# Seven state-gate products moved behind the drain of the first edge sweep, with their copies and one joint store

### What does this kernel compute?

```python
x = x + graph0(layernorm(x), basis, w_comp, bias, src, dst, edge_type_8)
x = x + ffn0(layernorm(x))
h = layernorm(x)                              # the state; 25 blocks
msg = h[src] + relvectors[edge_type_16]
red = segment_sum(msg, dst)                   # second edge sweep, gathers rows of h
gi, gh = red @ w_ih.T + b_ih, h @ w_hh.T + b_hh
n = tanh(i_n + r * h_n)                       # h_n = h @ w_hh[512:768].T (+ bias)
x = x + (1 - z) * n + z * h
x = x + ffn1(layernorm(x))
```

### Which lines change?

For blocks 18 to 24 the product, the copy and the store leave their turns of the drain. Behind the last turn TensorE makes all seven products in a row, into halves of four PSUM banks that the drain has left free; ScalarE copies them two blocks at a time into the buffer of `basis`, no longer needed there; and SyncE stores the seven blocks to `gh_table` with one DMA of 896 KB. The second sweep's wait on `gh_table` counts 18 single stores and this one. In turns 25 and 26 the signal of the aggregate is now given right after the aggregate's own matmuls and not after the product.

```diff
@@ -767,6 +767,11 @@
 
     AG, TR, L1A, L1B, L2, L3 = 2, 3, 4, 5, 6, 7
     GSTEPS = 14
+    LATE = range(NIT - 7, NB)
+    late_home = [(bank, slice(h * D, (h + 1) * D)) for bank in (AG, L1A, L1B, L2) for h in range(2)][0:len(LATE)]
+
+    def timely(i):
+        return not (isinstance(i, int) and i >= NIT)
     loads = [
         (m.basis, io["basis"].rearrange("(r p) d -> p r d", p=P)),
         (m.bias0[0:1, :], io["gnn_bias"].rearrange("(o d) -> o d", o=1)),
@@ -797,7 +802,7 @@
                 sp.wait_ge(norm2, ready.reg)
                 sp.dma_start(io["h_table"][at(i - 7), :], m.hn2).then_inc(stored, 16)
                 ready.up()
-            if out and not first(i, 8):
+            if out and not first(i, 8) and not (isinstance(i, int) and i > NIT):
                 sp.wait_ge(gh_out, ghr.reg)
                 sp.dma_start(io["gh_table"][at(i - 8), :], m.ghs).then_inc(gh_stored, 16)
                 ghr.up()
@@ -811,8 +816,9 @@
             if sweep and not last_sweep(i):
                 s.indices(sp, i + 1, halves=1 if isinstance(i, int) and i == NIT - 2 else 2)
         turns(sp, turn, 6, tail=2)
-        sp.wait_ge(gh_out, NB)
-        sp.dma_start(io["gh_table"][at(NB - 1), :], m.ghs).then_inc(gh_stored, 16)
+        sp.wait_ge(gh_out, LATE[0] + 4)
+        sp.dma_start(io["gh_table"][LATE[0] * P:NP, :].rearrange("(b p) d -> p b d", p=P), m.basis[:, 0:len(LATE), :]
+                     ).then_inc(gh_stored, 16)
 
     def gpsimd(g):
 
@@ -856,11 +862,7 @@
             if alone:
                 mm.then_inc(agg_half, 1)
 
-        def candidate(i, agg):
-            if not agg:
-                pe.wait_ge(x_agg, NB)
-                pe.wait_ge(gh_out, ghfree.reg)
-                ghfree.up()
+        def candidate(i):
             if isinstance(i, int) and i == 7:
                 pe.wait_ge(whn_in, 16)
             pe.wait_ge(in_hT, t2free.reg)
@@ -868,7 +870,7 @@
                 for f in range(2):
                     mm = pe.matmul(m.ps[:, AG, D + c * P:D + (c + 1) * P], m.whn[:, f, c * P:(c + 1) * P],
                                    m.hT[:, f, at(i - 7)], start=(f == 0), stop=(f == 1))
-            mm.then_inc(agg_half if agg else gh_task, 1)
+            mm.then_inc(agg_half, 1)
 
         def turn(i, stages):
             sweep, agg, norm_1, ffn, mix, norm_2, out = stages
@@ -891,7 +893,7 @@
                 if not first(i, 3):
                     pe.wait_ge(x_agg, agfree.reg)
                     agfree.up()
-                if out and not first(i, 8):
+                if out and not first(i, 8) and timely(i):
                     pe.wait_ge(gh_out, ghfree.reg)
                     ghfree.up()
                 aggregate(0)
@@ -940,9 +942,9 @@
             if sweep and not last_sweep(i):
                 s.sums(pe, 2)
             if agg:
-                aggregate(1, alone=not out)
-            if out:
-                candidate(i, agg)
+                aggregate(1, alone=not (out and timely(i)))
+            if out and timely(i):
+                candidate(i)
             if mix:
                 pe.wait_ge(weighted, wgt.reg)
                 wgt.up()
@@ -967,13 +969,26 @@
                                        m.a1[:, 2 + x, :], start=True, stop=True)
                 mm.then_inc(l2_task, 1)
         turns(pe, turn, 6, tail=1)
+        pe.wait_ge(x_agg, NB)
+        pe.wait_ge(gh_out, LATE[0])
+        pe.wait_ge(wt_done, NB)
+        pe.wait_ge(a2_done, NB)
+        pe.wait_ge(in_hT, NB)
+        for j, b in enumerate(LATE):
+            bank, cols = late_home[j]
+            for c in range(2):
+                for f in range(2):
+                    mm = pe.matmul(m.ps[:, bank, cols.start + c * P:cols.start + (c + 1) * P], m.whn[:, f, c * P:(c + 1) * P],
+                                   m.hT[:, f, at(b)], start=(f == 0), stop=(f == 1))
+            if j % 2 or b == NB - 1:
+                mm.then_inc(gh_task, 1)
 
     def scalar(act):
-        (wt, covered, sfree, t1, t2, ttfree, l1, a1free, lg, e2, l2, a2free, wtfree, gha, ghl, ghf) = (
+        (wt, covered, sfree, t1, t2, ttfree, l1, a1free, lg, e2, l2, a2free, wtfree, gha, ghf) = (
             Level(act, "f_a" + n, k) for n, k in (
                 ("wt", 1), ("covered", s.adds * (2 + 2 * PG)), ("sfree", 1), ("t1", 1), ("t2", 1), ("ttfree", 2),
                 ("l1", 1), ("a1free", 1), ("lg", 2), ("e2", 6), ("l2", 1), ("a2free", 1), ("wtfree", 1),
-                ("gha", 6), ("ghl", 1), ("ghf", 16)))
+                ("gha", 6), ("ghf", 16)))
         s.count_walk(act, covered)
         act.wait_ge(loaded, 16 * len(loads))
         act.wait_ge(setup, 2)
@@ -1036,13 +1051,9 @@
             if isinstance(i, int) and NIT + 2 <= i < NIT + 5:
                 act.activation(m.acc1[:, i - NIT - 2, :], m.zeros[:, 0:1].broadcast_to([P, ACCW1]), ACT.Copy
                                ).then_inc(m.acc_cleared, 1)
-            if out:
-                if agg:
-                    act.wait_ge(x_agg, gha.reg)
-                    gha.up()
-                else:
-                    act.wait_ge(gh_task, ghl.reg)
-                    ghl.up()
+            if out and timely(i):
+                act.wait_ge(x_agg, gha.reg)
+                gha.up()
                 if not first(i, 8):
                     act.wait_ge(gh_stored, ghf.reg)
                     ghf.up(16)
@@ -1057,6 +1068,11 @@
                     ins = act.activation(m.a2[:, k, :], m.ps[:, L2, k * P:(k + 1) * P], ACT.Relu, bias=m.b2[:, k:k + 1])
                 ins.then_inc(a2_done, 1)
         turns(act, turn, 6, tail=1)
+        for j in range(0, len(LATE), 2):
+            n = min(2, len(LATE) - j)
+            act.wait_ge(gh_task, j // 2 + 1)
+            act.activation(m.basis[:, j:j + n, :], m.ps[:, late_home[j][0], 0:n * D].rearrange("p (b d) -> p b d", b=n),
+                           ACT.Copy).then_inc(gh_out, 1)
 
     def vector(v):
         (rs, n1free, n2free, st, lg, gs, e1, e2, wtfree, spr, a2in, ag, l3, xa_done, xm_done, sl) = (Level(v, "f_v" + n, k) for n, k in (
@@ -1249,7 +1265,7 @@
     def at(b):
         return bass.ds(b * P, P)
     def sync(sp):
-        sp.wait_ge(m.gh_stored, 16 * NB)
+        sp.wait_ge(m.gh_stored, 16 * (NIT - 6))
         s.walk_sync(sp)
         row_ready, used = Level(sp, "c_row_ready", 2), Level(sp, "c_used", 1)
 
```

### What did one profiled run look like?

How to read it: one execution, slowest core, us unless ns; L and a number is a source line. 1 busy time by engine, 2 the same in 40 slices (tenths; PEclk the granted TensorE clock), 3 DMA queues, 4 the chain that set the end, 5 groups by cost and what they waited for, 6 DMA issues and landing times.

```text
span 1381.2 us, 28276 instructions
## 1 busy us (share of the span) xinstructions
PE 1211.1 (88%) x8404; PEld 1060.6 (77%) x8404; DVE 644.4 (47%) x2591; ACT 359.7 (26%) x979; POOL 849.2 (61%) x884
## 2 busy tenths in 40 slices
PE   4377898898988999978899999999999998479996
PEld 4246677777777777757789999999999997468885
DVE  6334556555555556451245545545545544422221
ACT  8001223222222223350013322322322324212221
POOL 2677777777777775017777777777777750014442
PEclk9557999999999899985679999999999999869998
DMA  7422222222222221133334444444444431575552
GB/s 250 133 54 52 52 55 69 68 59 65 67 58 66 67 61 52 41 113 96 107 104 143 134 145 144 131 145 144 131 145 146 130 114 46 177 253 183 184 183 84
DMA packets 94029, 153.65 MB, mean 111 GB/s; under 512 B 33377, under 2 KB 64556, under 8 KB 93840
## 3 DMA queue, kind: packets, MB, share of 16 engines
q0 software_dynamic: 37504, 102.29, 25.5%
q1 hardware_dynamic: 56464, 50.61, 11.4%
HBM read 123.66 MB, written 28.77 MB: 110 GB/s over the span
## 4 chain that ended last, share of the span: by engine, by line
PE 55%; POOL 22%; issue 11%; DMA 4%; DVE 3%; ACT 1%; SPq 1%; DVEq 0%; POOLq 0%; ACTq 0%
POOL work L519 17%; PE ps L553 10%; PE ps L1762 8%; PE ps L1385 6%; POOL region L519 5%; PE ps L1361 3%; PE ps L1364 3%; PE ps L1328 3%; PE ps L852 3%; DMA work<-g_table,src_now 2%; PE ps L1748 2%; PE ps L926 2%; PE ps L546 2%; PE ps L1306 2%; PE ps L1397 2%
## 5 line engine op out<-in xcount | busy, mean ns | idle before, releaser
L519 POOL DMA_INDIRECT region<-h_table,src_now x392 | 392.2, 1000 | 194.0 <-issue 193.1
L519 POOL DMA_INDIRECT work<-g_table,src_now x392 | 382.9, 977 | 121.5 <-issue 119.7
L553 PE MATMUL ps<-region 128*128 128x48 f32 x1568 | 213.3, 288 | 16.5 <-DMA region<-h_table,src_now 10.5
L553 PEld LDWEIGHTS ps<-region 128*128 128x128 f32 x1568 | 203.9, 207 | 24.0 <-DMA region<-h_table,src_now 14.6
L546 PE MATMUL ps<-work 128*128 128x128 f32 x784 | 149.2, 318 | 82.4 <-DMA work<-g_table,src_now 55.6
L649 DVE TENSOR_TENSOR region<-region,ps 128x128 f32 x392 | 112.8, 288 | 196.2 <-PE ps L546 138.1
L546 PEld LDWEIGHTS ps<-work 128*128 128x128 f32 x784 | 112.6, 207 | 118.2 <-DMA work<-g_table,src_now 70.0
L1721 POOL DMA_INDIRECT hT<-rows,work x32 | 30.8, 962 | 161.2 <-DVE work L1674 94.4
L852 PE MATMUL ps<-work 128*128 128x256 f32 x400 | 117.8, 447 | 2.5 <-ACT work L990 2.5
L1762 PE MATMUL ps<-region,work 128*128 x512 | 116.4, 381 | 0.0
L1762 PEld LDWEIGHTS ps<-region,work 128*128 128x128 f32 x512 | 95.5, 191 | 11.8
(11 more groups left out here) (247 smaller groups left out, 1828.0 us busy)
## 6 DMA issues: line engine op xcount, KB each, us to landing
rows<-work SPq DMA_DIRECT2D x25, 512.0 KB
region<-in_Wd SPq DMA_DIRECT2D x8, 1024.0 KB, 11.8
work<-g_table,src_now POOLq DMA_INDIRECT x392, 2.5
region<-h_table,src_now POOLq DMA_INDIRECT x392, 2.8
work<-in_xT SPq DMA_DIRECT2D x5, 640.0 KB, 9.4
h_table<-work SPq DMA_DIRECT2D x25, 128.0 KB, 1.8
gh_table<-edges SPq DMA_DIRECT2D x25, 128.0 KB, 2.2
region<-gh_table SPq DMA_DIRECT2D x25, 128.0 KB
```

Of the source, the lines that this page charges most:

```text
L519: g.indirect_dma_start(self.ring[:, j, :], None, self.table, bass.IndirectOffsetOnAxis(ap=self.m.src_now[:, j:j + 1], axis=0)).then_inc(se ...
L553: pe.matmul(m.ps[:, k % 2, c * GWIN:(c + 1) * GWIN], self.ring[:, j, c * P:(c + 1) * P], m.hot1[:, j, :], start=(j % SG == 0), stop=(j % S ...
```

### How fast was the old version?

| | before |
|---|---|
| time, median of 3 (lowest to highest) | 1378.19 us (1377.87 to 1383.08) |
| profiled execution: time, span | 1383.79 us, 1381.2 us |
| busy: TensorE, GpSimd, VectorE, ScalarE | 1211.1, 849.2, 644.4, 359.7 us |
| last gather of the first sweep to first of the second | GpSimd idle 74.78 us, until 616.18 us |
| granted TensorE clock, mean | 0.901 |

### What did the forecast say?

Bound by the drain's serial chain: TensorE's last turns, the last normed block's store, then GpSimd's second sweep. About 3.0 us gained, perhaps 0.5 us lost by GpSimd: 1378.2 - 2.5 = 1375.7 us, 8 times in 10 between 1371.5 and 1381.0 us.

### What happened to the run time?

Change in run time: +0.34%.

The changed kernel takes 1384.35 us (median of 20 runs, 1381.06 to 1387.69) where the kernel before takes 1379.35 us (median of 20 runs, 1375.66 to 1384.68). The ratio is 1.0034, 95% interval 1.0023 to 1.0045: slower by 3.2 to 6.2 us, which is under half a per cent. The single runs of the two kernels overlap, but the interval is clear of 1.

A forecast was written before the change was run, and what follows sets the result against it.

The forecast's parts named there:

- The first gather comes about 3.0 us earlier, as the last store does: At the drain's end, the last store (1.73 us, unchanged) and the second sweep's first gather come 3.0 us earlier, near 613.2 us.
- The product comes off TensorE's queue in full, 2.2 us, in turns 25 and 26, and by at most 0.8 us in turns 27 to 29: In the drain, 1.09 us comes off each of turns 25 and 26, at most 0.27 us each of turns 27 to 29.
- Seven products take about 14 us at the low clock, and TensorE is 8 us late for the first sums: Behind the drain, products of 2.05 us each run from about 611 to 625 us; first sums were due near 617 us.
- The ring of 16 tiles holds the lag, and GpSimd loses 0.5 us: Early second sweep: 20 us of gathers just hold TensorE's lag, it catches up 2 us in 10; GpSimd loses perhaps 0.5 us.
- The way to the other side: Second sweep's first turns: late joint store delays index loads; GpSimd and low-clock TensorE lose 6 to 10 us, about 1383 us.
- In the other direction the stretch of low clock in the drain could vanish, for about 1372 us: Inside the drain, the low-clock stretch could vanish, making the kernel faster than forecast, about 1372 us.

### Why was the prediction wrong?

The forecast was 1375.7 us within 1371.5 to 1381.0, slightly faster; the kernel took 1384.35 us, 5.0 us more than the 1379.35 us of before. Of the 8.7 us between forecast and result, 1.2 us is the start: the forecast began at 1378.19 us, the median of three runs, and twenty gave 1379.35 us. The rest is in the steps.

**The main cause.** Moving the seven products behind the drain (the turns of the first sweep that have no gathers) put them ahead of an increment that GpSimd needs. TensorE's first instruction of the second sweep, `pe.sem_inc(self.summed, PG)`, tells GpSimd that the ring of 16 gathered tiles is free; it is the sweep's first credit. In the program of TensorE it stands behind the products, so it came only when 40 of their 56 weight loads had passed. The first gather of the second sweep started 9.44 us after the start of the drain's last norm, and 3.81 us after it before the change. That is 5.6 us lost on the path that sets the end, against 2.4 us that the shorter drain gave in the traces: 3.3 us net, where 3.2 to 6.2 us were measured. With the increment moved ahead of the products and nothing else changed, the gap was 3.78 us again and the kernel took 1377.73 us, ratio to before 0.998 (0.996 to 0.9999), where the changed kernel had 1.0034 (1.0023 to 1.0045). The reverse shows it too: the kernel before, with six more products put ahead of the increment and its drain as it was, had a gap of 8.31 us and took 2.8 us more (0.3 to 5.1).

The increment came at 616.6 us, while the products' matmuls ran on to 618.79 us (609.86 + 8.93): 16 of the 56 weight loads were still to come. In the kernel before with six more products it came at 619.9 us, with 17 of their 48 still to come. The Trainium skill says, in "Perfetto Trace Analysis", section "Sequencer Loop", that a sequencer pushes engine instructions into a queue and carries out control instructions itself. The trace agrees: the credit ran about 16 records ahead of the array. That is also why before the change one product of eight records ahead of it did not delay it: the product started at 614.09 us and the credit came at 614.1 us.

Step by step:

- **The first gather comes about 3.0 us earlier, as the last store does.** This step failed. It took the store of `h_table` as the only thing that the first gather waits for, because the chain of waits of before ended there. The second condition, the credit, was put at nothing. It came at 614.1 us before the change, with about 1.2 us to spare (an estimate: a gather follows the credit by 0.9 us, 616.6 to 617.52 us after the change, and before it the first one started at 616.18 us). The change pushed it back relative to the last norm, and it cost 5.6 us. The code had it: `gather_start` waits for `summed`, and `start_sums` gives it.
- **The product comes off TensorE's queue in full, 2.2 us, in turns 25 and 26, and by at most 0.8 us in turns 27 to 29.** The mechanism was right. In turns 25 and 26 the aggregate's matmuls cover VectorE's weighting, and nearly the whole product comes off; in the other three nothing covers it, and little does. The size was high: 1.8 us and 0.6 us, 2.4 us and not 3.0. Leaving out a product gave back less than its 1.09 us even where VectorE was covered, because the mix's first matmuls took 0.63 us where they took 0.43 us right behind the product.
- **Seven products take about 14 us at the low clock, and TensorE is 8 us late for the first sums.** They took 8.93 us: the granted clock was 0.50 until about 614.8 us and 1.00 from there to their end. In the changed kernel TensorE waited 2.99 us for the first rows, as the gathers were later still. With the credit first, it reached the sums at 621.04 us, 8.2 us behind the first gather where it was 4.1 us behind it before the change (620.23 and 616.18 us): 4.1 us late, half of the figure.
- **The ring of 16 tiles holds the lag, and GpSimd loses 0.5 us.** The ring held, and a loss of GpSimd can't be seen: with the credit first all this work was there, and the first eight gathers took 10.8 us as before the change. The kernel was no slower than one that left the products, copies and store out (1377.73 and 1380.21 us, intervals overlapping).
- **The way to the other side** was that the joint store lands only after 630 us, so that SyncE loads the second turn's indices late and 6 to 10 us are lost. It had nearly the right time, 1383 us, by the wrong road: the joint store was issued at 619.24 us and took 5.4 us to land, near 624.6 us. The index load behind it was issued at 629.14 us, 11.6 us behind the first gather, and before the change 12.4 us behind it (628.59 us). It held up nothing.
- **In the other direction the stretch of low clock in the drain could vanish, for about 1372 us.** In the trace of the changed kernel it moved and cost about 1.4 us where it had cost 3.2. It was absent from one trace, that of the kernel before with six more products and the credit ahead of them, and that execution took 1385.75 us: its going brought no such time.

What stays open: the net of 3.3 us is 1.7 us under the median of 5.0 us. It is 2.6 us, and so under the measured interval, if the 0.7 us counts that the late start gave back in the first eight gathers (10.8 to 10.0 us). The second sweep itself took 507.7 to 511.7 us in six traces, and the difference arises in its first 128 gathers, while TensorE's granted clock changes between its levels. That is as much as the rest, but no run separates the two. Open too is the gain of the shorter drain: the traces give 2.4 us, but with the products, copies and store left out the ratio to before was 1.0001 (0.9985 to 1.0016), which is at most 2.1 us faster.

### What carries over to other kernels?

When work is put behind a stage on an in-order engine, look at what that engine does next for others: a semaphore increment, above all a first credit for a ring or a buffer, can be delayed by the work put ahead of it, and the chain of waits of the kernel before doesn't name it as long as something else comes last. List every wait of the instruction that starts the next stage and how much each has to spare (here about 1.2 us), not only the one that comes last. What it has to spare is counted to the instruction that it releases, not to the event that came last: that event can have steps of its own behind it. And give such credits as soon as what they promise is true, ahead of work that has nothing to do with them: here that took the loss of 5.0 us away (1384.35 to 1377.73 us); whether a gain is left is hardly clear, with an interval that ends at 0.9999 of before.

### What did the runs show of the hardware that was not expected?

- Five of the six traces have one short stretch of low clock in the drain: 5.33 us for 24 matmul records at 583 us before (2.78 us elsewhere), 1.67 for 0.86 us at 601 us after the change, 3.5 to 3.6 us for 1.97 at 554 to 569 us in three others. It costs 1.4 to 3.2 us and stands elsewhere in most traces, about as much as the change is worth. The sixth, with six more products behind the drain of before and the credit first, has none. The granted clock in the window of 600 to 610 us after the change was 0.57, between the two levels of 1.2 and 2.4 GHz as an average. The Trainium skill says, in "TensorE: Matmul & The Clock Gate", section "What's actually happening", that the default state of the array is throttled and activity releases it. The products behind the drain agree: TensorE was 5.1 of 10 us busy in 600 to 610 us, and the clock rose, near 614.8 us, while it worked without a pause from 609.86 us on. The stretch in the drain of the kernel before doesn't follow from it: TensorE was busy 10.0 of the 10 us from 570 to 580 us, had a pause of 1.2 us, and the clock was 0.50 over 583 to 586 us while it worked. What sets the place of such a stretch is not shown.
- The first eight gathers of the second sweep took 10.8 us where they started as soon as `h_table` had landed, and 10.0 to 10.1 us where the credit held them for longer (both traces with a late credit). The late start so gave back 0.7 us; why is not shown.
